# Reordering the work between the patches' gathers and the first scan step, and moving the addition of ln_b into the scan

## The diff under test

- The fillers before the patches, the normed rows and the convolution fall from 16, 8 and 8 to 4, 7 and 2; two single fillers are put beside the level-0 projection.
- `interpolated(0)` runs before the patches' transposes; ACT orders the patches before the last of the squares and does the level-0 copies before it loads the square-root table.
- The statistics of the first image half are read from PSUM, while ACT copies the tokens in two halves, in other banks than those being read.
- The transposed rows are copied by ACT and DVE in parallel. The x projection writes its low and high channels to separate banks and signals them separately; x is copied, and the convolution started, in two parts.
- The dt matmuls start on the first part of u; B and C come before the high part of dt; the gate's Silu stands between the two Silus of the convolution.
- `add_shift` (GpSimd, adds ln_b to the tokens) leaves the stretch ahead of the scan for scan steps 1, 5 and 9.

The diff, cut to its core:

```diff
 
         RUNS = [(2 * P + K - 1, L), (0, P), (P, 2 * P + K - 1)]
         NORMS = [(0, 2), (0, 0), (0, 1), (1, 0), (2, 0), (1, 1), (2, 1), (1, 2), (2, 2)]
-        WARM = {"input weights": 10, "coarse levels": 2, "fine patches": 16, "normed rows": 8, "convolution": 8,
+        WARM = {"input weights": 10, "coarse levels": 2, "fine patches": 4, "normed rows": 7, "convolution": 2,
                 "first step": 12, "router's rows": 14, "counts": 6, "slots": 4, "first tile": 6}
         STEPS = NJ * S
 
...
             w = width(n)
             return (ps[:, 4:6, 0:2 * w].rearrange("p b (k n) -> p b k n", k=2),
                     ps[:, 3 if n < 2 else 4, 0:2 * w].rearrange("p (k n) -> p k n", k=2))
+
+        def x_high(n):
+            return (3, 0) if n < 2 else (5, 256)
 
         def xt_bank(n):
             return (7, 6) if n < 2 else (4, 5)
...
                 nc.gpsimd.tensor_tensor(h_tok[:, JS[n], :, :], h_tok[:, JS[n], :, :],
                                         ln_gb[:, 1:2, :].to_broadcast([P, NB, C]), ALU.add).then_inc(hb_rdy, 1)
 
-            add_shift(0)
-            add_shift(1)
             for at in range(STEPS):
-                if at == 9:
-                    add_shift(2)
+                if at in (1, 5, 9):
+                    add_shift(at // 4)
                 pool.wait_ge(scanned, at + 1)
                 if at < STEPS - S:
                     nc.gpsimd.tensor_copy(carry[:, at % S, :].rearrange("p (q o) -> p q o", o=1),
...
                 if n == 2:
                     pe.wait_ge(fused_sb, 2)
                 for b in range(NB):
-                    nc.tensor.transpose(ps[:, a, P * b:P * b + P], xn[:, j, b, 0:P], ident)
+                    mm = nc.tensor.transpose(ps[:, a, P * b:P * b + P], xn[:, j, b, 0:P], ident)
+                mm.then_inc(xt_ps, 1)
                 for i in range(2):
                     for pair in range(2):
                         hb = CB * pair
...
                                               start=True, stop=True)
                 mm.then_inc(xt_ps, 1)
 
-            def project(xz, bank, n):
+            def project(xz, n, out_low, high_bank, at):
 
                 pe.wait_ge(xt_ready, 2 * n + 2)
                 low, high = slice(C * xz, C * xz + P), slice(C * xz + P, C * xz + C)
-                out_low = (ps[:, bank, 256:512], ps[:, bank + 1, 0:256])
-                out_high = [ps[CB * pair:CB * pair + CB, bank + 1, 256:512] for pair in range(2)]
+                out_high = [ps[CB * pair:CB * pair + CB, high_bank, at:at + 256] for pair in range(2)]
                 for pair in range(2):
                     nc.tensor.matmul(out_low[pair], ip_a[:, low], xt_a[:, 256 * pair:256 * pair + 256],
                                      start=True, stop=False, skip_group_check=True)
                 for pair in range(2):
+                    hb = CB * pair
+                    low_done = nc.tensor.matmul(out_low[pair], ip_b[hb:hb + CB, low], xt_b[hb:hb + CB, :],
+                                                start=False, stop=True, skip_group_check=True)
+                for pair in range(2):
                     nc.tensor.matmul(out_high[pair], ip_a[:, high], xt_a[:, 256 * pair:256 * pair + 256],
-                                     start=False, stop=False, skip_group_check=True)
-                for pair in range(2):
-                    hb = CB * pair
-                    nc.tensor.matmul(out_low[pair], ip_b[hb:hb + CB, low], xt_b[hb:hb + CB, :],
-                                     start=False, stop=True, skip_group_check=True)
+                                     start=at == 0, stop=False, skip_group_check=True)
                 for pair in range(2):
                     hb = CB * pair
                     mm = nc.tensor.matmul(out_high[pair], ip_b[hb:hb + CB, high], xt_b[hb:hb + CB, :],
                                           start=False, stop=True, skip_group_check=True)
-                return mm
+                return low_done, mm
 
             def x_projection(n):
                 if n == 1:
                     pe.wait_ge(abs_rdy, 2)
                     pe.wait_ge(linear_rdy, 2)
-                project(0, 4, n).then_inc(x_ps, 1)
+                low_done, done = project(0, n, [ps[:, 4 + pair, 0:256] for pair in range(2)], *x_high(n))
+                low_done.then_inc(x_ps, 1)
+                done.then_inc(x_ps, 1)
 
             def z_projection(n, bank):
-                project(1, bank, n).then_inc(z_ps, 1)
+                project(1, n, (ps[:, bank, 256:512], ps[:, bank + 1, 0:256]), bank + 1, 256)[1].then_inc(z_ps, 1)
 
             def u_rows(pair, n):
                 hb, t = 64 * pair, slice(*RUNS[n])
...
                 return o.rearrange("p (i n) -> p i n", i=2)
 
             def dt_low(n):
-                pe.wait_ge(u_ready, 2 * n + 2)
+                pe.wait_ge(u_ready, 2 * n + 1)
                 o = [two(ps[:, 4 + pair, 0:2 * width(n)]) for pair in range(2)]
                 for pair in range(2):
                     nc.tensor.matmul(o[pair], dw[:, 0, 0:P], u_rows(pair, n)[0], start=True, stop=False, skip_group_check=True)
+                pe.wait_ge(u_ready, 2 * n + 2)
                 for pair in range(2):
                     hb = 64 * pair
                     mm = nc.tensor.matmul(o[pair], dw[hb:hb + 64, 1, 0:P], u_rows(pair, n)[1],
...
                     pe.wait_ge(abs_rdy, 5)
                     pe.wait_ge(linear_rdy, 5)
                 w = ((dw[:, 0, P:C], dw[:, 1, P:C]), (bc[:, 0, :], bc[:, 1, :]))
-                for k in range(2):
+                for k in (1, 0):
                     for pair in range(2):
                         hb = 64 * pair
                         nc.tensor.matmul(two(ps[hb:hb + 64, bank[k], 0:2 * width(n)]), w[k][0], u_rows(pair, n)[0],
                                          start=True, stop=False, skip_group_check=True)
-                for k in range(2):
                     for pair in range(2):
                         hb = 64 * pair
                         mm = nc.tensor.matmul(two(ps[hb:hb + 64, bank[k], 0:2 * width(n)]), w[k][1][hb:hb + 64],
...
             keep_warm(WARM["coarse levels"], 4)
             coarse_levels()
             pe.wait_ge(ld_mix, 16 * N_MIX)
-            pe.wait_ge(x_out, 1)
+            pe.wait_ge(x_out, 2)
             dt_low(0)
             dt_high_and_bc(0)
             coarse_rows()
             keep_warm(WARM["fine patches"], 0)
+            interpolated(0)
             patch_transposes(0)
+            keep_warm(1, 7)
             fine_level(0)
-            interpolated(0)
+            keep_warm(1, 7)
             fused_tokens(0)
             keep_warm(WARM["normed rows"], 0)
             norm_transposes(1)
             x_projection(1)
             z_projection(1, 6)
             keep_warm(WARM["convolution"], 0)
-            pe.wait_ge(x_out, 2)
+            pe.wait_ge(x_out, 4)
             dt_low(1)
             dt_high_and_bc(1)
 
...
             def fused_tokens(jt):
                 act.wait_ge(fused_ps, jt + 1)
                 o = patch_bank(jt)[2]
+                if jt == 0:
+                    nc.scalar.activation(h_tok[:, jt, 2:4, :].rearrange("p b c -> p (b c)"), ps[:, o + 1, 0:2 * C], ACT.Copy)\
+                        .then_inc(high_copied, 1)
+                    act.wait_ge(low_stats, 1)
+                    nc.scalar.activation(h_tok[:, jt, 0:2, :].rearrange("p b c -> p (b c)"), ps[:, o, 0:2 * C], ACT.Copy)\
+                        .then_inc(fused_sb, 1)
+                    return
                 nc.scalar.activation(h_tok[:, jt, :, :].rearrange("p (h b) c -> p h (b c)", h=2), ps[:, o:o + 2, 0:2 * C],
                                      ACT.Copy).then_inc(fused_sb, 1)
 
...
                     .then_inc(std_rdy, 1)
 
             def transposed(n):
-                act.wait_ge(xt_ps, n + 1)
                 a, b64 = xt_bank(n)
+                act.wait_ge(xt_ps, 2 * n + 1)
                 nc.scalar.activation(xt_a[:, :], ps[:, a, :], ACT.Copy).then_inc(xt_ready, 1)
-                nc.scalar.activation(xt_b[:, :], ps[:, b64, 0:2 * P], ACT.Copy).then_inc(xt_ready, 1)
+                if n != 1:
+                    act.wait_ge(xt_ps, 2 * n + 2)
+                    nc.scalar.activation(xt_b[:, :], ps[:, b64, 0:2 * P], ACT.Copy).then_inc(xt_ready, 1)
 
             def x_of(n):
                 j = JS[n]
-                act.wait_ge(x_ps, n + 1)
-                nc.scalar.activation(x3[:, :, K - 1 + P * j:K - 1 + P * j + P], six(4), ACT.Copy).then_inc(x_out, 1)
+                t = slice(K - 1 + P * j, K - 1 + P * j + P)
+                b, at = x_high(n)
+                act.wait_ge(x_ps, 2 * n + (2 if n == 2 else 1))
+                nc.scalar.activation(x3[:, 0:NB, t].rearrange("p (b k) n -> p b k n", b=2),
+                                     ps[:, 4:6, 0:256].rearrange("p b (k n) -> p b k n", k=2), ACT.Copy).then_inc(x_out, 1)
+                act.wait_ge(x_ps, 2 * n + 2)
```

(76 more changed lines are left out.)

## What the kernel has to compute

```python
def _level(x, idx, W, b, p, gp):          # level 0: p=1, level 1: p=2, level 2: p=4
    t = patches(x, p)[:, idx].reshape(Bsz, h * h // gp, gp * p * p * C)
    return t @ W.T + b
tok = concatenate([lev0, interp(lev1), interp(lev2)], -1) @ Wf.T + bf
h = concatenate([tok, txt], 1)            # layer norm, without scale, gives the block's input

xz = x @ in_proj_w.T; x_branch, z = split(xz, 2)
u = silu(causal_depthwise_conv(x_branch, K=4) + conv_b)
dt = softplus(u @ dt_w.T + dt_b); Bv = u @ B_w.T; Cv = u @ C_w.T
h_t = exp(dt_t * A) * h_(t-1) + dt_t * B_t * u_t      # 16 states for each channel
y = (sum over states of h_t * C_t + D * u) * silu(z)
r = y @ out_w.T + residual
out = (r - mean(r)) / sqrt(var(r) + 1e-5) * ln_g + ln_b
# then the router, the top 2 of 8 experts for each token, GELU feed-forward
```

## Baseline

| what | before |
|---|---|
| time, median of 3 runs (lowest, highest) | 466.94 us (464.62, 469.35) |
| time of the profiled execution; its span | 466.17 us; 464.4 us |
| busy share PE, DVE, ACT, POOL | 84%, 64%, 42%, 48% |
| mean granted TensorE clock | 0.913 of full speed |
| granted clock in tenths, slices 1 to 10 of 40 (11.6 us each) | 9 9 7 9 9 9 9 7 8 9 |
| issue to landing of a gather, median | 2.4 us |
| first multiply of scan step 0 begins | 79.92 us |
| first operation of the text chunk's convolution (L1385) | 0.49 us |
| idle time of GpSimd between the operations of an undisturbed scan step | 0.82 to 0.84 us |
| PE on the chain from the patches' transposes to dt, without fillers | 12.3 us, of it 1.49 interpolation, 1.18 high projection of x, 1.10 first half of dt |

### Its profile

One profiled execution on the slowest core, in us unless ns is written; L12 is line 12 of the kernel. 1 busy time (PEld: TensorE's weight loads), 2 busy tenths in 40 slices (PEclk: granted clock), 3 DMA queues, 4 the chain that ended last, 5 costly groups with the idle time before them and its releaser, 6 DMA issues.

```text
span 464.4 us, 6760 instructions
## 1 busy us (share of the span) xinstructions
PE 388.4 (84%) x2317; PEld 289.9 (62%) x2317; DVE 296.1 (64%) x477; ACT 193.3 (42%) x455; POOL 223.8 (48%) x195
## 2 busy tenths in 40 slices
PE   5899878978955886879768977899999999999970
PEld 4456546544523543536434655879999999999960
DVE  4524268899999999999999557553443444343400
ACT  1536146556723455443654021015444444445330
POOL 6777730543734644565425102244656565656341
PEclk9979999789987995999969987589999999999996
DMA  6210003334242672667536641322232323323223
GB/s 183 58 9 4 7 1 106 79 92 103 83 122 85 178 207 77 185 186 185 163 115 176 242 151 62 104 56 40 44 60 41 57 44 55 48 51 48 41 25 111
DMA packets 33382, 42.76 MB, mean 92 GB/s; under 512 B 8301, under 2 KB 23390, under 8 KB 32782
## 3 DMA queue, kind: packets, MB, share of 16 engines
q1 hardware_dynamic: 26030, 34.76, 25.8%
q0 software_dynamic: 7328, 7.71, 10.8%
HBM read 36.55 MB, written 7.08 MB: 94 GB/s over the span
## 4 chain that ended last, share of the span: by engine, by line
PE 43%; issue 18%; DVE 17%; POOL 11%; DMA 5%; ACT 4%; POOLq 0%; SPq 0%; DVEq 0%; ACTq 0%
PE ps L1013 13%; POOL w_all L576 9%; PE ps L996 8%; DVE w_all L1459 5%; PE ps L1002 5%; DMA sum_dram<-u_cm,tok_row 3%; DVE ps L1454 3%; PE ps L768 3%; DVE y_cm L1389 2%; PE ps L972 2%; PE ps L827 1%; PE ps L986 1%; DVE y_cm L1385 1%; POOL carry L571 1%; DVE stats L1335 1%
## 5 line engine op out<-in xcount | busy, mean ns | idle before, releaser
L576 POOL TENSOR_TENSOR w_all<-w_all 128x768 f32<-128x768 f32 x48 | 81.6, 1699 | 29.8 <-DVE w_all L1459 24.0
L1459 DVE TENSOR_TENSOR_SCAN w_all<-decay,ps 128x780 f32<-128x780 f32 x48 | 85.4, 1778 | 1.6
L607 POOL DMA_INDIRECT sum_dram<-u_cm,tok_row x31 | 50.2, 1620 | 61.5 <-ACT u_cm L1301 49.2
L827 PE MATMUL ps<-w_all,cst 128*128 128x512 f32 x96 | 59.7, 707 | 7.4 <-POOL w_all L576 7.0
L547 POOL DMA_INDIRECT w_all<-in_pix,gidx x42 | 43.3, 1031 | 14.9 <-issue 12.5
L1286 ACT ACTIVATE u_cm<-ps,x_cm 128x128 f32<-128x128 f32 x96 | 26.6, 377 | 54.5 <-PE ps L1002 54.5
L1454 DVE TENSOR_TENSOR ps<-dtu_cm,ps 128x768 f32<-128x768 f32 x48 | 45.4, 946 | 2.1 <-PE ps L811 1.7
L768 PE MATMUL ps<-cst 128*128 128x256 f32 x148 | 41.3, 441 | 5.3 <-DMA cst<-in_cst 5.3
L571 POOL COPY carry<-w_all 128x6 f32<-128x6 f32 x32 | 6.8, 212 | 76.3 <-DVE w_all L1459 74.6
L1197 ACT ACTIVATE decay<-dt_cm,a_neg 128x512 f32<-128x512 f32 x48 | 34.2, 712 | 16.3 <-DVE dt_cm L1421 10.1
L592 POOL DMA_INDIRECT dt_cm<-x_dram,tok_in x31 | 31.3, 1008 | 19.3 <-DVE gate_s L1624 10.1
(11 more groups left out here) (216 smaller groups left out, 710.4 us busy)
## 6 DMA issues: line engine op xcount, KB each, us to landing
w_all<-c_dram SPq DMA_DIRECT2D x48, 256.0 KB, 3.4
w_all<-c_dram SPq DMA_DIRECT2D x96, 64.0 KB, 3.5
w_all<-in_w_all SPq DMA_DIRECT2D x16, 289.0 KB, 3.9
w_all<-in_w_all SPq DMA_DIRECT2D x4, 1156.0 KB, 7.0
x_dram<-x_cm SPq DMA_DIRECT2D x3, 384.0 KB, 3.5
sum_dram<-h_tok SPq DMA_DIRECT2D x3, 384.0 KB, 3.9
out<-sum_dram SPq DMA_DIRECT2D x4, 288.0 KB, 3.7
w_all<-in_pix,gidx POOLq DMA_INDIRECT x42, 2.4
```

Source lines behind the costliest of these rows:

```text
L576: nc.gpsimd.tensor_tensor(segments(hcs[at % 2]), inner(states[at % 2]), segments(c_sb[at % RING]), ALU.mult).then_inc(hc_rdy, 1)
L607: pool.indirect_dma_start(sum_dram, bass.IndirectOffsetOnAxis(ap=tok_row[:, i:i + 1].bitcast(U32), axis=0), y_out[:, i % 2, :], None, comp ...
L827: nc.tensor.matmul(sums[:, 0:4 * P], ident, hcs[at % 2][:, 0:4 * P], start=False, stop=at % S == S - 1, skip_group_check=True)
L1459: v.tensor_tensor_scan(states[p], decay[:, at % RING, :], wide(p), 0.0, ALU.mult, ALU.add).then_inc(scanned, 1)
```

## A guess before measuring

The prediction took the time to follow a chain from the first scan step's start at 79.92 us. Five gains sum to about 10.3 us; less 1 us for each moved addition, about 8.3 remain: 458.5 us, range 454 to 464.5.

## On the chip

Run time went down by 1.4%.

The changed kernel takes 460.57 us (median of 8 runs, 456.57 to 463.0) against 466.06 us (8 runs, 464.62 to 469.35). The ratio is 0.986, 95% interval 0.983 to 0.989: 6.5 us faster, with 5.0 to 8.1 in the interval. The profiled execution took 460.29 us, its span is 458.5 us (before: 466.17 and 464.4).

A forecast was written before the change was run, and what follows sets the result against it.

The forecast's parts named there:

- the five gains: Ahead of the scan: patches, statistics from PSUM, split copies, convolution's first operation, dt matmuls; about 10.3 us in all.
- The 4.00 us as contention: Convolution's first operation, 4.00 us beside two GpSimd shift additions against 0.49 in the first run; moving them gives back 3.5.
- Statistics from PSUM: Statistics read straight from PSUM hide the token copy, 0.82 us.
- Split copies of the transposed rows and of x: Splitting these copies starts the convolution about 1.7 us earlier (0.3 and 1.4).
- dt matmuls on the first half of u: Ahead of the scan, 1.10 us of dt matmuls start earlier; a table load then binds, so 0.8 us counted.
- The patches: Level-0 patches: fewer fillers and patches ordered ahead of the table load take off 2 us; interpolation leaves the chain, 1.49.
- The slower case that I had named: Shorter fillers lower the clock from patches to scan, 8.5 us of TensorE work doubles, additions cost 1.8 each: 468.6 us.
- The interpolation: Its matmuls, 1.49 us, leave the chain because they run before the patches come.
- The additions in the scan: Two additions moved into scan steps, where GpSimd waits some 0.8 us of each step: 1 us charged for each.

The follow-up runs named there:

- e1: The changed kernel with 12 instead of 4 fillers ahead of the patches, nothing else: 461.76 us, ratio 0.988 to the kernel before.
- e3: The changed kernel with the first two shift additions put back between the gathers and the scan: 464.71 us, ratio 0.9925 to the kernel before.
- e6: The changed kernel with the second shift addition in scan step 6 instead of 5, nothing else: 460.17 us, ratio 0.9844 to the kernel before.

## Looking back

### Why the prediction was right

The prediction was 458.5 us with a range of 454 to 464.5; 460.57 was measured. The direction and four of the five gains that I had added up held. The first, an earlier start of the patches' matmuls (3.5 us), failed outright. That the time still came within 2.1 us is partly luck: the scan steps took back 1.0 us where I had charged 2.0, for another reason than mine.

**The main cause: two things, each worth some 3 us.** First, VectorE no longer waits for GpSimd in the convolution. With the two shift additions moved alone, the convolution's first operation fell from 4.00 to 0.49 us and the kernel took 0.9935 of the time before (3.0 us less, 1.2 to 4.9). Second, the chain from the fused tokens to dt is shorter, by 0.80, 1.66 and 0.91 us in three stretches of the profiled runs; the whole change with the two additions put back took 0.9925 (3.5 us less, 1.2 to 5.8). The two add up to the 6.5 us of the ratio 0.986, but either is uncertain by some 2 us, so which is larger is not shown. The parts of the second were read from the traces; none was run alone.

**The 4.00 us as contention: right, 3.5 predicted, 3.49 found** as the shortening of the convolution. I had put most of the 4.00 us of its first operation down to the two additions of `ln_b` that GpSimd ran at the same time. The operation had lasted until both additions (3.59 us) were done: it ran from 58.65 to 62.65 us, they from 58.76 to 62.35. It took 4.00 us beside the additions and 0.49 without them, in the changed kernel and with the move alone. What in the two operations holds up the one on VectorE, no trace shows.

**Statistics from PSUM: right.** The layer norm's statistics no longer wait for the copy of the tokens out of PSUM: 0.82 predicted, 0.80 found between the end of fusing and the deviation. The four statistics take as long from PSUM as they did from SBUF, about 1.2 us.

**Split copies of the transposed rows and of x: right, in part by luck.** 1.7 predicted as an earlier start of the convolution, 1.66 found. The parts were 1.38 for x and more than the 0.3 expected for the rows (0.65, since ScalarE starts on the first half, at 52.71 us, while the second is still transposed, until 53.26); 0.3 was lost to fillers that ran past the end of the normalisation at a low clock (0.71 from 48 to 52 us; the 14 took 4.41 us, against 3.19 in e1).

**dt matmuls on the first half of u: right.** 0.8 predicted, 0.91 found; ScalarE's table load (1.28 us, until 62.81) is what binds there, as expected, since its first operation on dt starts at 62.93 though the matmuls for it were done at 62.26.

**The patches: wrong.** I took off 2 us for fewer fillers ahead of the patches' transposes and 1.49 for the interpolation, which no longer stands behind them, 3.5 in all; 0.1 was lost. The transposes did start 2.4 us earlier, at the landing of the last gather that they need. Some of that is run to run: with the additions moved alone, whose code is the same up to there, they started at 41.76 us instead of 42.76 in the timelines. And that the gather landed at 40.05, where I had expected it, is luck, since it was issued 1.57 us later than before. But 4 fillers in place of 16 left TensorE idle for 3.68 us just before, and the granted clock was 0.50 from 40.5 to 48 us, against 1.00 before. The transposes, the level-0 projection and the fusing took 1.05, 1.90 and 2.56 us instead of 0.45, 1.07 and 1.32, and two single fillers on that path, also slow (1.06 and 1.22 us against 0.60 and 0.70 in e1), added some 0.6. Eight more fillers kept the clock at 1.00 and brought the first multiply from 73.16 to 70.93 us. I had named this danger, for the whole stretch; it came for part of it and I had left it out of the sum. The clock fell in the same way, to 0.50 and 0.56 from 40.5 to 48 us, in the two other traces where four fillers left a gap ahead of the transposes (4.67 and 3.59 us), and stayed at 1.00 in all five where none opened.

**The slower case that I had named: a part of it came.** That the shorter fillers would lower the granted clock up to the scan and the 8.5 us of TensorE work double was my estimate. The trace of before has such a doubling: at a granted clock of 0.50 from 26 to 32 us the first four dt matmuls of the text chunk took 2.03 us, at 1.00 from 66 to 71 us the four of the first image half took 1.10. Behind the gap in the changed kernel the transposes, the level-0 projection and the fusing took 5.51 us instead of 2.84, 1.94 times as long, at 0.50. That is 2.67 us more, not 8.5: the clock was back at 1.00 from 52 to 64 us (0.71 from 48 to 52), and the x projection's first four matmuls took 1.10 us as before. The two additions, which take 1.80 and 1.81 us, lengthened the scan by 0 and 1.49 us, not by 1.8 each. So the time stayed 8 us under 468.6.

The interpolation was also too large a term. It took 1.49 us, but ScalarE copied the level-0 result beside it (45.15 to 45.83 us), so that only 0.76 stood in the way of the fusing.

**The additions in the scan: the size was off, and so was the reason.** I charged 1 us for each of the two additions that moved into scan steps, as time that GpSimd lacks. The one in step 1 cost nothing: the scans around it stay 2.67 us apart. The one in step 5 cost 1.49, since it holds up four normalisations of VectorE (4.09 instead of 2.61 us), the same contention as in the convolution. With that addition in step 6 instead they took 2.60 us, and no other step became longer than in the changed kernel.

In the profiled runs, 6.76 us were won at the first multiply where I had 10.3, and 1.0 was lost in the scan where I had 2.0. Beside the 1.49, 1.27 was won ahead of the scan of step 3, at a clock of 0.76 against 0.58, and some 0.8 lost in small pieces in other steps. The 1.27 goes with the clock and need not come with the change: with the same additions but 12 fillers ahead of the patches, that step took about as long as before (4.42 us, against 4.49 before and 3.22 after).

### What to carry to other kernels

A VectorE operation many times longer than its own twin elsewhere in the trace (here 4.00 and 0.49 us) deserves a look at GpSimd's timeline; when the GpSimd work moves, it has to go where VectorE has only operations that the trace shows undisturbed (here the scan and the multiply on PSUM), or the stall moves with it (4.09 us for the normalisations with the addition in step 5, 2.60 with it in step 6). Taking fillers out pays, as far as these runs show, only down to the moment at which the awaited data lands: each time that TensorE idled 3.6 to 4.7 us ahead of the transposes, the matmuls behind the gap ran at about half the clock (0.50, 0.50 and 0.56 from 40.5 to 48 us). How many fillers reach that moment changes from run to run with the clock of the work ahead of them: four left a gap of 3.68 us in one run of the new order and none in another, where the text chunk's matmuls had run at 0.50 from 28 to 32 us instead of at 1.00. A gain ahead of a long stretch with idle TensorE should be read at the end of its own stretch as well as in the total, since the total also holds where the clock happens to fall later (in e1 one scan step took 5.08 us instead of 2.67).

### What the runs showed of the hardware that was not expected

- The clock falls at different moments in runs of the same or nearly the same program, and moves the time by more than some of the terms above. The text chunk's first dt matmuls took 2.03 us in the profiled run before, at a granted clock of 0.50 from 26 to 32 us, and 1.11 in the changed kernel at 1.00. With 12 fillers ahead of the patches instead of 4 the first multiply of the scan came at 70.93 us in one run and at 73.53 in another, of the same code up to there. Of the eight runs of the changed kernel the fastest, 456.57 us, has the highest mean clock, 0.916; the slowest, 463.0 us, has 0.901, but so has one of 459.71 us.
- How long TensorE idled does not by itself tell whether the clock falls. The same 2.17 us ahead of the same matmuls, at about 200 us, were followed by a clock of 0.50 with 12 fillers ahead of the patches and by 1.00 with 4. In the profiled run before, 3.25 us ahead of the dt matmuls were followed by 1.00 (four of them took 1.10 us); with the additions moved alone, 1.29 and 1.06 us on either side of the transposes of the normed rows were followed by 0.50 (four matmuls of the x projection took 2.05 us instead of 1.10).
- A single scan step went from 2.67 to 5.08 us when the matmuls that lead to it ran at a clock of 0.50 (e1). In the changed kernel, at 1.00, VectorE was busy for 2.64 of the 2.67 us of this step and TensorE for 2.39; in e1 VectorE was busy for 2.74 of the 5.08 us and TensorE for 4.91.
- Not every VectorE operation is held up by GpSimd. The scan (1.78 us) and the multiply with one operand in PSUM (0.94 to 0.97) keep their length beside GpSimd's 1.7 us multiply; so does the `TENSOR_SCALAR` that reads PSUM (0.75 us beside the additions in e3, 0.75 without them). The `TENSOR_SCALAR` operations on tiles in SBUF (0.49 to 4.00 us in the convolution, 2.60 in e6 to 4.09 for the four of step 5) and the cast (0.28 to 2.07 us in e3) do not, nor does `SCALAR_TENSOR_TENSOR` (0.76 to 2.08 us in the second image half's convolution before, beside a GpSimd multiply).
